# A two-sweep graph network on one core: a ring of fifteen instead of thirteen 1 MB load buffers, paid for with a smaller transfer scratch and a shared work buffer

**Profiler page.** The page is one execution under the profiler, slowest core; times in us unless marked ns, Lnnn a source line. Parts: engine busy times, 40 slices in busy tenths (PEclk is TensorE's granted clock), DMA queues, the critical chain, the costliest instruction groups (busy, mean ns, idle before and its releaser), DMA issues.

```text
span 1451.3 us, 12040 instructions
## 1 busy us (share of the span) xinstructions
PE 1410.7 (97%) x5056; PEld 558.4 (38%) x5056; DVE 705.3 (49%) x503; ACT 62.5 (4%) x110; POOL 37.6 (3%) x25
## 2 busy tenths in 40 slices
PE   4999999999999999999999999999999999999997
PEld 2333233343333443444433443444433443333332
DVE  5322431625455746938915653835726915544234
ACT  1210000000000000000000000000000000000000
POOL 2100000000000000000000000000000000000020
PEclk9999999999999999999999999999999999999999
DMA  9999999998996986967964999989999999999998
GB/s 371 420 421 403 422 387 421 392 422 368 400 421 268 421 343 259 422 245 291 384 250 160 423 393 369 397 340 423 361 358 421 393 333 422 422 422 405 407 421 338
DMA packets 77030, 542.07 MB, mean 373 GB/s; under 512 B 9392, under 2 KB 9392, under 8 KB 11440
## 3 DMA queue, kind: packets, MB, share of 16 engines
q1 hardware_dynamic: 76032, 541.10, 92.0%
q10 hardware_dynamic: 944, 0.20, 0.1%
HBM read 539.16 MB, written 2.10 MB: 373 GB/s over the span
## 4 chain that ended last, share of the span: by engine, by line
PE 92%; DMA 6%; ACTq 0%; DVE 0%; issue 0%; ACT 0%; DVEq 0%
PE acc L192 72%; PE side L192 16%; DMA ring<-in_adj 5%; PE prod L250 2%; PE turned L244 1%; DMA bias<-in_b 1%; PE side L274 1%; PE acc L283 1%; PE prod L259 1%; ACTq L618 0%; ACT cat L612 0%; DVE square L524 0%; DVE centred L521 0%; DVE square L518 0%; DVE xres L527 0%
## 5 line engine op out<-in xcount | busy, mean ns | idle before, releaser
L192 PE MATMUL acc<-ring,cat 128*128 128x512 f32 (+1 forms) x3296 | 1090.9, 596 | 7.7 <-DMA ring<-in_adj 5.9
L192 PEld LDWEIGHTS acc<-ring,cat 128*128 128x128 f32 (+1 forms) x3296 | 430.0, 164 | 640.6 <-issue 623.7
L464 DVE SCALAR_TENSOR_TENSOR tally<-ring,tally 128x2048 bf16<-128x2048 f32 x241 | 552.5, 2292 | 248.7 <-DMA ring<-in_adj 235.4
L192 PE MATMUL side<-ring,cat 128*64 128x512 f32 x1152 | 257.3, 596 | 1.3 <-DMA ring<-in_adj 1.3
L192 PEld LDWEIGHTS side<-ring,cat 128*64 128x64 f32 x1152 | 78.8, 137 | 155.5 <-issue 151.5
L512 DVE TENSOR_TENSOR partial<-partial,side 128x512 f32<-128x512 f32 x35 | 24.1, 688 | 161.1 <-PE side L192 161.1
L670 POOL TENSOR_TENSOR rstd<-var,minus_half 128x8 f32<-128x8 f32 x16 | 26.2, 1639 | 1338.4 <-DVE var L443 1338.4
L490 DVE TENSOR_TENSOR pre<-acc,partial 64x512 f32<-64x512 f32 x14 | 9.6, 689 | 104.6 <-PE acc L192 104.4
L482 DVE TENSOR_TENSOR pre<-acc,partial 64x512 f32<-64x512 f32 x16 | 11.0, 688 | 95.7 <-PE acc L192 95.5
L449 DVE SCALAR_TENSOR_TENSOR node<-centred,rstd 128x512 f32<-128x512 f32 x16 | 11.1, 693 | 45.7 <-PE turned L244 32.1
L461 DVE TENSOR_SCALAR tally<-ring 128x2048 bf16<-128x2048 f32 x15 | 18.4, 1224 | 29.3 <-DMA ring<-in_adj 29.1
(11 more groups left out here) (48 smaller groups left out, 193.8 us busy)
## 6 DMA issues: line engine op xcount, KB each, us to landing
ring<-in_adj SPq DMA_DIRECT2D x512, 1024.0 KB, 12.3
xres<-in_x SPq DMA_DIRECT2D x8, 256.0 KB, 15.2
out<-xres SPq DMA_DIRECT2D x8, 256.0 KB, 16.5
w0a<-in_w ACTq DMA_DIRECT2D x2, 16.0 KB, 6.3
w0x<-in_w ACTq DMA_DIRECT2D x2, 16.0 KB, 7.8
w1a<-in_w ACTq DMA_DIRECT2D x2, 16.0 KB, 7.5
w<-in_w ACTq DMA_DIRECT2D x2, 16.0 KB, 8.9
w1x<-in_w ACTq DMA_DIRECT2D x2, 16.0 KB, 9.7
```

The source lines that it names most:

```text
L192: return nc.tensor.matmul(out, weights, ring[:, n % RING, s, half * HALF:(half + 1) * HALF], start=start, stop=False, skip_group_check=True)
L464: nc.vector.scalar_tensor_tensor(out=dst[:, :], in0=tiles, scalar=0.0, in1=dst[:, :], op0=ALU.not_equal, op1=ALU.add).then_inc(counted, 1)
```

**Starting point.**

| | us |
|---|---|
| time, median of 3 runs | 1451.93 (1451.44 to 1454.02) |
| the profiled execution: its own time | 1453.13 |
| span in the profile | 1451.3 |
| TensorE (PE) busy | 1410.7 (97%) |
| VectorE (DVE) busy | 705.3 (49%) |
| load queue q1 | 541.10 MB, 92.0% of the span on its engines |
| issue of a ring transfer to its landing, median | 12.3 |

**Computes.**

```python
deg = jnp.maximum((adj != 0).astype(jnp.float32).sum(-1), 1.0) ** (-0.5)
h = jnp.maximum(_layernorm(x, axis=-1), 0.0)
y = h
for k in range(2):
    y = jnp.tanh(jnp.concatenate([adj @ y, y], axis=1) @ W[k])
x = x + y
h = jnp.maximum(_layernorm(x, axis=-1), 0.0)
x = x + relu((h - deg[:, None] * (adj @ h)) @ W1 + b)
```

**Modification.** The ring gets 15 slots instead of 13. Two slots take 16 KB of each partition. The kernel is built with a dynamic transfer scratch of 2048 bytes instead of the default size, and `square` becomes another name for `pre`, which drops a buffer of 2 KB per partition. VectorE gets two waits for its own normalisation steps ahead of the sums that write `pre`. The work and the order of loads stay as they were.

```diff
-RING = 13
+RING = 15
@@
         pre = sb("pre", [P, HALF])
         act_t = sb("act_t", [P, HALF])
         centred = sb("centred", [P, GW])
-        square = sb("square", [P, GW])
+        square = pre
@@
             def x1_sum(row):
                 dve.wait_ge(pair_read, swept[row])
+                dve.wait_ge(norm_step, 6 * NB)
                 dve.wait_ge(self_kept, NB)
@@
             def x2_sum(r):
                 dve.wait_ge(pair_read, summed[r])
+                dve.wait_ge(norm_step, 6 * (NB + LAST - r))
                 dve.wait_ge(agg2_kept, 2 * (r + 1))
@@
-    nc = bacc.Bacc("TRN2", target_bir_lowering=False, num_devices=1)
+    nc = bacc.Bacc("TRN2", target_bir_lowering=False, num_devices=1, dynamic_dma_scratch_size=2048)
```

**Outcome.** Change in run time: -0.42%.

| | before | after |
|---|---|---|
| time, median | 1451.68 us (8 runs, 1450.67 to 1455.28) | 1445.86 us (8 runs, 1443.89 to 1448.94) |
| ratio to before | 1 | 0.9958, 95% interval 0.9949 to 0.9967 |
| span in the profile | 1451.3 us | 1442.9 us |
| TensorE busy | 1410.7 us | 1405.6 us |
| load queue q1 | 541.10 MB, 92.0% | 541.10 MB, 92.3% |

The change makes the kernel 0.42% faster, 5.8 us.

The account below looks back on a forecast made before the run. The prediction took TensorE as the bound nearly everywhere, and adjacency-matrix loads in a few stretches. Gains of 4.5 us in the first sweep and 1.0 us at the end gave -5.5 us, 1451.9 to 1446.4 us, range 1444.5 to 1449.8 us.

Parts of the forecast that it names:

- The stops in the first sweep: TensorE's waits for loads in the first sweep's rows 1 and 2: two more slots bring TensorE 4.5 us earlier.
- The end: Late loads near the end of the last sweep: of TensorE's 1.3 us wait, 1.0 us should go.
- The shared buffer and the smaller scratch: VectorE's added waits cost about nothing; the smaller transfer scratch costs nothing as long as the descriptors don't use it.
- The sum: Whole kernel: 5.5 us less, from 1451.9 to 1446.4 us; faster by over 0.2% with chance 0.83.

**Why the prediction was right.**

**The main cause.** Thirteen slots were too few in the two stretches where the loads set TensorE's pace, the ends of rows 1 and 2 of the first sweep and the last blocks of the second, and one slot more would have been enough for nearly all of the gain. With the ring alone set back to thirteen, and the rest of the change kept, the kernel took 1451.65 us, a ratio of 1.0003 (0.9992 to 1.0014) to the kernel before; with fourteen slots 1446.89 us (ratio 0.997), with fifteen 1445.86 us (0.9958), with twelve it was 0.57% slower than before. By stages in the profiles:

| slots | rate lost, 90 to 120 and 180 to 210 us | products of row 2 start at | from the last products to the end | still to be moved then |
|---|---|---|---|---|
| 12 | 7.5 us | 269.56 us | 81.2 us | 30.5 MB |
| 13, before | 4.7 us | 266.80 us | 77.3 us | 29.6 MB |
| 13, rest of the change | 6.0 us | 268.18 us | 77.6 us | 29.3 MB |
| 14 | 1.8 us | 263.43 us | 75.4 us | 28.3 MB |
| 15 | 0.1 us | 263.24 us | 75.4 us | 27.3 MB |
| 13, two diagonal blocks passed once | 0.2 us | 262.33 us | 77.9 us | 29.3 MB |

The products are those of `to_nodes`, which stand at fixed places of TensorE's program. The rate lost is 30 us times the shortfall from 422 GB/s in each slice. Take it from the start of row 2's products, and 261.6 to 263.2 us is left in all six kernels: up to there the end of the loads is what counts, and it moves with the queue's pauses.

**The stops in the first sweep: right.** The prediction took the two losses of rate (1.7 and 3.0 us) for pauses of a full ring whose slots a diagonal block holds, and expected TensorE 4.5 us earlier. Measured: the losses fell to 0.1 us, and row 2's products came 3.6 us earlier in the span. In that execution TensorE got its first weights later (its first product at 22.07 instead of 20.51 us); counted from row 0's products (104.70 and 106.19 us) to row 2's it is 162.1 - 157.05 = 5.05 us. Against the kernel with thirteen slots and the rest of the change, whose first product came at 21.90 us, it is 268.18 - 263.24 = 4.9 us. So the gain is 3.6 to 5.05 us, with the forecast in between. The hold is shown, too: without the second pass over two diagonal blocks the longest wait of the issuing queue there went from 25.6 to 3.1 us, the loss to 0.2 us, and row 2's products came 4.5 us earlier, although 14 us of TensorE's work were gone. The other 9.5 us were waited for: the recorded waits for loads rose from 5.9 to 12.1 us, which shows too little, as the next paragraph has it.

**The end: right in kind, too small, and with the wrong reason.** The prediction took the 1.2 us of rate lost from 1320 to 1350 us for what made the last loads late, and expected 1.0 us of a recorded wait of 1.3 us. It was 77.3 - 75.4 = 1.9 us. The reason fails on two kernels that lost only 0.3 us there (418 GB/s): with thirteen slots and the rest of the change the end took 77.6 us, with twelve 81.2 us. What differs is how much is left to move when TensorE starts the last products, 1 MB less for each slot (the last column of the table: 85 us from the last products on, times the rate; the stores of the result, the same in all, are in it). Before, and then after:

```profile
1373.96:1458.96 85.00, 67.81 (x320) 23.47 (x320) 27.99 (x43) 1.07 (x2) 10.55 (x1) 0.96 0.84 348
```

```profile
1367.48:1452.48 85.00, 67.13 (x321) 23.66 (x320) 27.99 (x43) 1.07 (x2) 10.55 (x1) 0.96 0.78 321
```

In the 150 us before these products the queue moved 414 to 418 GB/s in all six kernels, so this lead is older. It fits a queue that last stood at a full ring in the slice from 1170 to 1200 us (347 GB/s before) and from there on is ahead by the slots it has; no run tests that by itself.

The size was wrong, too, since the wait of 1.3 us is worth more than it shows. TensorE's timeline of the kernel before, at the first stop of the first sweep, shows it (start us, us busy, what, and in brackets the idle time before it):

```profile
149.76 13.47 PE L192 MATMUL acc<-ring,cat 128*64 128x512 f32 x62
163.50 1.94 PE L192 MATMUL acc<-ring,cat 128*64 128x512 f32 x8 [0.27 <-DMA ring<-in_adj]
165.99 1.94 PE L192 MATMUL acc<-ring,cat 128*64 128x512 f32 x8 [0.55 <-DMA ring<-in_adj]
168.46 1.94 PE L192 MATMUL acc<-ring,cat 128*64 128x512 f32 x8 [0.54 <-DMA ring<-in_adj]
```

Each load feeds eight of these matmul records. Unhindered, eight take 13.47 x 8/62 = 1.74 us; loads come 2.48 us apart. So each costs 0.74 us, of which 0.55 us is shown as idle; the rest is in the busy time, 1.94 us instead of 1.74 us for eight. Over the 14 waits of the kernel before that is some 2.7 us beyond the 7.2 us recorded, 9.9 us. With fifteen slots four waits are left, 2.3 us recorded and 3.1 us by the same measure. The difference of 6.8 us agrees with the two gains, 5.05 and 1.9 us.

**The shared buffer and the smaller scratch cost nothing: right.** With the two of them alone the ratio is 1.0003.
**The sum.** Forecast were 5.5 us (1451.9 to 1446.4 us), 4.5 us for the stops in the first sweep and 1.0 us for the end; the medians differ by 5.8 us. The spans of the two profiles differ by 8.4 us, which splits into 3.6 us up to row 2, 1.9 us at the end and 2.9 us around 760 us. The last item is a fall of TensorE's clock in the profiled execution of the kernel before, for 6.8 us; it was also in the profile with fourteen slots and in neither that with twelve nor that with fifteen, so it is not credited to the change. Nor does the clock make the difference of the medians: over all executions its mean was 0.997 with fifteen slots (eight) and 0.998 before (25). Without the fall 5.5 us are left. That this is the forecast to the tenth is luck: the first item came out 0.9 us below its forecast and the second 0.9 us above.

**What stays open.** With fifteen slots TensorE still waits 2.3 us for loads at the two stops, at a queue that runs at 420 to 422 GB/s from 30 us to there. More slots should not help that; sixteen were not tried. With twelve slots row 2's products came 2.8 us later, where two pauses of one transfer each, 5.0 us, were expected, and the end took 3.9 us longer, where one transfer, 2.5 us, was; why wasn't tried.

**What to carry to other kernels.**

Size a prefetch ring by its longest hold: look for the stretch where the transfer queue drops from its full rate just ahead of a stop of the consumer. The missing bytes over the rate are the time to be had, and slots beyond that bring nothing (here one of the two did nearly all of it). Where the stop comes long after the ring was last full, as at the end here, the rate just ahead of it says little: compare what is left to load at the same place of the program, 1 MB less for each slot of 1 MB. When the queue sets the pace, taking work from the consumer gains nothing: of 14 us of matmuls left out 4.5 us came back, and those by freeing slots. Before adding up recorded waits, compare the spacing of the stalled groups with that of unstalled ones, and split a difference of two spans at landmarks before crediting it to a change.

**What the runs showed of the hardware.**

The clock of TensorE after the same wait was not the same in every execution. In the kernel before TensorE was busy for 1.83 us of the 4 us ahead of 760 us, then ran at the lower of its two levels, 1.2 GHz, for 6.8 us, and lost 2.9 us; with fifteen slots it was busy for the same 1.83 us of the corresponding 4 us (752.44 to 756.44 us) and stayed at 2.4 GHz. So what TensorE did in this wait doesn't tell the two apart. The Trainium skill, "TensorE: Matmul & The Clock Gate", section "Part 1: The HAM clock gate", has it that the clock follows how busy the engine has recently been, between exactly these levels, and that one kernel can differ from run to run. These profiles agree on the two levels and on the difference from run to run; that the clock follows how busy the engine was, these two waits don't show.
